# Running the second layer of a spectral convolution as three float32r passes

### Which function is being tuned?

```python
# x: (1, 256, 256, 768) float32; 8 blocks of 96 channels; lam = 0.01
xf = rfft2(x, axes=(1, 2), norm='ortho').reshape(1, 256, 129, 8, 96)
o1 = relu(complex_matmul(xf, w1) + b1)           # per block, 96 -> 96, real and imaginary
o2 = softshrink(complex_matmul(o1, w2) + b2, lam)
out = irfft2(o2.reshape(1, 256, 129, 768), s=(256, 256), norm='ortho') + x
```

### What was edited?

The relu of the first layer is written by ACT as float32r (`hid_hi`). DVE then forms the low part from the same PSUM bank in one operation, max(bank, 0) minus the high part, 96x512 elements (`split_hid`). It stands in the DVE stream behind the W tile's work of the step. The first layer of the next step, which writes that bank again, and the second layer wait for the low part instead of for ACT. The weights are split once at the start. For each half of the rows, the second layer's two float32 matmuls of 192 columns become six float32r matmuls of 192 columns, so twelve in a step in place of four. To make room, the threshold's two buffers are single instead of double, the halves of the forward and inverse W splits share tiles, and `vev` is single.

```diff
+        vmov_hi, vmov_lo = wmov_hi, wmov_lo
-        vev = sb("vev", [128, 2, PAIR])
+        vev = sb("vev", [128, PAIR])
-        hid = sb("hid", [BLOCK + 1, 2, 2, SIDE])
-        above = sb("above", [128, 2, 2, 2 * BLOCK])
-        shrunk = sb("shrunk", [128, 2, 2, 2 * BLOCK])
+        hid_hi = sb("hid_hi", [BLOCK + 1, 2, 2, SIDE], F32R)
+        hid_lo = sb("hid_lo", [BLOCK, 2, 2, SIDE], F32R)
+        above = sb("above", [128, 2, 2 * BLOCK])
+        shrunk = sb("shrunk", [128, 2, 2 * BLOCK])
-        m2 = sb("m2", [BLOCK + 1, NBLOCKS, 3, BLOCK])
+        m2 = sb("m2", [BLOCK + 1, 2, NBLOCKS, 3, BLOCK], F32R)
...
 def layer1(u, b):
                 if i >= 1:
-                    pe.wait_ge(hid_done, u.count(2, b - 1))
+                    pe.wait_ge(hid_lo_done, u.count(2, b - 1))
...
 def layer2(u, b):
-                pe.wait_ge(hid_done, u.count(2, b - 1))
+                pe.wait_ge(hid_lo_done, u.count(2, b - 1))
...
-                    nc.tensor.matmul(bank, hid[:, s, 0, ky], m2[:, blk, 1:3], start=True, stop=False)
-                    mm = nc.tensor.matmul(bank, hid[0:BLOCK, s, 1, ky], m2[0:BLOCK, blk, 0:2],
-                                          start=False, stop=True)
+                    for p, (data, part, bias) in enumerate(((hid_hi, 0, 1), (hid_hi, 1, 1), (hid_lo, 0, 0))):
+                        rows = BLOCK + bias
+                        nc.tensor.matmul(bank, data[0:rows, s, 0, ky], m2[0:rows, part, blk, 1:3],
+                                         start=p == 0, stop=False)
+                        mm = nc.tensor.matmul(bank, data[0:BLOCK, s, 1, ky], m2[0:BLOCK, part, blk, 0:2],
+                                              start=False, stop=p == 2)
...
+            def split_hid(u, b):
+
+                n = 2 * u.first + b
+                dve.wait_ge(hid_hi_done, u.count(2, b))
+                if n >= 3:
+                    dve.wait_ge(l2_mm, u.count(2, b - 2))
+                nc.vector.scalar_tensor_tensor(hid_lo[:, (n - 1) % 2].rearrange("p t y -> p (t y)"),
+                                               l1_bank[0:BLOCK, :], 0.0,
+                                               hid_hi[0:BLOCK, (n - 1) % 2].rearrange("p t y -> p (t y)").bitcast(F32),
+                                               ALU.max, ALU.subtract).then_inc(hid_lo_done, 1)
...
 def unit(g, u, reg):   # DVE
                     if j:
                         inv_step(j, tile)
+                    if 1 <= 2 * (KX * g + u) + b < STEPS + 1:
+                        split_hid(Index(KX * g + u, reg, SPAN), b)
                     k, tile = forward_at(g, u, b, reg, late=0)
                     if k and fwd_split(k):
                         split_fwd(k, tile)
```

More of the change, by code:

```diff
@@ L167, in spectral_conv @@
         wout = sb("wout", [128, 2, 2, 2, PAIR])
-        wmov_hi = sb("wmov_hi", [128, 2, PAIR], F32R)
-        wmov_lo = sb("wmov_lo", [128, 2, PAIR], F32R)
+        wmov_hi = sb("w_hi", [128, 2, PAIR], F32R)
+        wmov_lo = sb("w_lo", [128, 2, PAIR], F32R)
+        vmov_hi, vmov_lo = wmov_hi, wmov_lo
         vmov = sb("vmov", [128, 2, 2, 2, PAIR])
-        vmov_hi = sb("vmov_hi", [128, 2, PAIR], F32R)
-        vmov_lo = sb("vmov_lo", [128, 2, PAIR], F32R)
         xr = sb("xr", [128, 2, 2, 2, 2, GC])
-        vev = sb("vev", [128, 2, PAIR])
+        vev = sb("vev", [128, PAIR])
         vw = sb("vw", [128, 2, 2, PAIR])
@@ L220, in spectral_conv @@
         spec_hi_done, spec_lo_done = sem("spec_hi_done"), sem("spec_lo_done")
-        hid_done = sem("hid_done")
+        hid_hi_done, hid_lo_done = sem("hid_hi_done"), sem("hid_lo_done")
         above_done, shrunk_done = sem("above_done"), sem("shrunk_done")
@@ L281, in vw_of, with vev_of @@
             if j.first >= ALONE and j.slot:
-                return [part[:, :, :, :].rearrange("p v e c -> p (v e c)") for part in (above, shrunk)]
+                return [hf[:, form].rearrange("p v e c -> p (v e c)") for form in range(2)]
             return [vw[:, form].rearrange("p v c -> p (v c)") for form in range(2)]
+        def vev_of(j, form):
+            return pf[:, 0].rearrange("p v e c -> p (v e c)")[:, 0:PAIR] if j.first >= ALONE and form else vev[:, :]
         def vp_of(j):
@@ L621, in inv_even @@
                 if j.first >= 1:
-                    act.wait_ge(vw_done, j.count(2, form - 1))
-                nc.scalar.activation(vev[:, form], inv_bank(j, 2 * form)[:, 0:PAIR], ACT.Copy).then_inc(vev_done, 1)
+                    act.wait_ge(vw_done, j.count(2, form - 1 if j.first > ALONE else form))
+                nc.scalar.activation(vev_of(j, form), inv_bank(j, 2 * form)[:, 0:PAIR], ACT.Copy).then_inc(vev_done, 1)
             def split_fwd(k, tile):
@@ L647, in step @@
                     act.wait_ge(l2_mm, u.count(2, b - 2))
-                    if n >= 5:
-                        act.wait_ge(shrunk_done, u.count(2, b - 4))
-                    nc.scalar.activation(above[:, (n - 3) % 2].rearrange("p e c -> p (e c)"),
+                    if n >= 4:
+                        act.wait_ge(shrunk_done, u.count(2, b - 3))
+                    nc.scalar.activation(above[:, :, :].rearrange("p e c -> p (e c)"),
                                          l2_bank[:, 0:PAIR], ACT.Relu, bias=minus2l[:, 0:1]).then_inc(above_done, 1)
@@ L676, in step @@
                         act.wait_ge(ih_mm, v.count(2, -2))
-                    nc.scalar.activation(shr_hi[:, v.slot, :, blk], shrunk[:, (n - 3) % 2],
+                    nc.scalar.activation(shr_hi[:, v.slot, :, blk], shrunk[:, :, :],
                                          ACT.Copy).then_inc(shr_hi_done, 1)
@@ L683, in step @@
                         act.wait_ge(l2_mm, u.count(2, b - 2))
-                    nc.scalar.activation(hid[0:BLOCK, (n - 1) % 2].rearrange("p t y -> p (t y)"),
-                                         l1_bank[0:BLOCK, :], ACT.Relu).then_inc(hid_done, 1)
+                    nc.scalar.activation(hid_hi[0:BLOCK, (n - 1) % 2].rearrange("p t y -> p (t y)"),
+                                         l1_bank[0:BLOCK, :], ACT.Relu).then_inc(hid_hi_done, 1)
             def unit(g, u, reg):
@@ L759, in prepare_ones @@
                 nc.vector.memset(spec_hi[BLOCK:BLOCK + 1, :, :, :].bitcast(F32), 1.0).then_inc(prepared, 1)
-                nc.vector.memset(hid[BLOCK:BLOCK + 1, :, :, :], 1.0).then_inc(prepared, 1)
+                nc.vector.memset(hid_hi[BLOCK:BLOCK + 1, :, :, :].bitcast(F32), 1.0).then_inc(prepared, 1)
                 steps[0] = 3
@@ L783, in prepare @@
                                                  -1.0, None, ALU.mult))
+                prep(nc.vector.tensor_scalar(raw_m[bias, 1], raw_m[bias, 1], LAMBDA, None, ALU.add))
                 for at, t in ((1, 0), (2, 1)):
-                    prep(nc.vector.tensor_copy(m2[top, :, at], raw2[top, :, :, t]))
-                    prep(nc.vector.tensor_scalar(m2[bias, :, at], raw2[bias, :, :, t], LAMBDA, None, ALU.add))
-                prep(nc.vector.tensor_scalar(m2[top, :, 0], m2[top, :, 2], -1.0, None, ALU.mult))
+                    for rows in (top, bias):
+                        prep(nc.vector.tensor_copy(m2[rows, 0, :, at], raw2[rows, :, :, t]))
+                        prep(nc.vector.tensor_tensor(m2[rows, 1, :, at], raw2[rows, :, :, t],
+                                                     m2[rows, 0, :, at].bitcast(F32), ALU.subtract))
+                for part in range(2):
+                    prep(nc.vector.tensor_scalar(m2[top, part, :, 0], m2[top, part, :, 2].bitcast(F32),
+                                                 -1.0, None, ALU.mult))
                 assert steps[0] == PREPARED
@@ L824, in step @@
                     dve.wait_ge(above_done, u.count(2, b - 2))
[L825 to L828, removed]
+                    if n >= 4:
+                        dve.wait_ge(shr_lo_done, u.count(2, b - 3))
+                    nc.vector.scalar_tensor_tensor(shrunk[:, :, :].rearrange("p e c -> p (e c)"), l2_bank[:, 0:PAIR],
+                                                   0.0, above[:, :, :].rearrange("p e c -> p (e c)"),
                                                    ALU.min, ALU.add).then_inc(shrunk_done, 1)
@@ L839, in step @@
                     v, blk = (u - 1, 0) if b else (u - 2, 1)
-                    nc.vector.tensor_tensor(shr_lo[:, v.slot, :, blk], shrunk[:, (n - 3) % 2],
+                    nc.vector.tensor_tensor(shr_lo[:, v.slot, :, blk], shrunk[:, :, :],
                                             shr_hi[:, v.slot, :, blk].bitcast(F32),
                                             ALU.subtract).then_inc(shr_lo_done, 1)
+            def split_hid(u, b):
[7 more added lines that the diff above has]
+                                               ALU.max, ALU.subtract).then_inc(hid_lo_done, 1)
             def unfold_w(j, form):
@@ L850, in unfold_w @@
                 odd, to = inv_bank(j, 2 * form + 1), vw_of(j)[form]
```

(6 more changed lines are left out.)

### Where does the old version spend its time?

How to read it: one execution, slowest core, us unless ns; L and a number is a source line. 1 busy time by engine, 2 the same in 40 slices (tenths; PEclk the granted TensorE clock), 3 DMA queues, 4 the chain that set the end, 5 groups by cost and what they waited for, 6 DMA issues and landing times.

```text
span 6177.4 us, 125072 instructions
## 1 busy us (share of the span) xinstructions
PE 5766.4 (93%) x33514; PEld 4985.1 (81%) x33514; DVE 4776.8 (77%) x6331; ACT 3601.0 (58%) x7201; POOL 3027.6 (49%) x2404
## 2 busy tenths in 40 slices
PE   5669999999999999999999999999999999997665
PEld 2339999999988888888888888888899999995222
DVE  9996666666577777777777777777688888887666
ACT  2337777777666666666666666666666666663111
POOL 3334454454456666666566666666222222224665
PEclk7779999999999999999999999999999999998666
DMA  7785555555578888888888888888766766768999
GB/s 225 243 253 162 169 173 167 168 174 166 166 235 255 257 256 256 256 250 255 247 254 255 253 256 261 254 255 249 216 208 209 216 211 208 216 212 246 296 292 269
DMA packets 1431307, 1415.90 MB, mean 229 GB/s; under 512 B 115258, under 2 KB 1430722, under 8 KB 1431108
## 3 DMA queue, kind: packets, MB, share of 16 engines
q1 hardware_dynamic: 1338916, 1335.02, 72.4%
q10 hardware_dynamic: 92192, 78.67, 4.0%
HBM read 809.25 MB, written 603.98 MB: 229 GB/s over the span
## 4 chain that ended last, share of the span: by engine, by line
PE 84%; DVE 6%; issue 6%; POOL 3%; DMA 0%; DVEq 0%; SPq 0%; POOLq 0%; ACT 0%; ACTq 0%
PE h_bank L460 15%; PE l_bank L495 11%; PE l_bank L494 11%; PE l_bank L475 8%; PE l_bank L479 6%; PE l_bank L477 6%; PE fwd_bank L526 5%; PE inv_bank L559 5%; PE ih_odd L507 4%; PE ih_even L507 4%; PE l_bank L481 4%; PE inv_bank L563 2%; PE fwd_bank L531 2%; DVE pf L742 2%; DVE wmov L800 1%
## 5 line engine op out<-in xcount | busy, mean ns | idle before, releaser
L742 POOL TENSOR_TENSOR pf<-hf 128x384 f32<-128x384 f32 x744 | 766.7, 1060 | 1272.1 <-DVE wmov L800 1272.1
L933 POOL TENSOR_TENSOR vp<-vw 128x768 f32<-128x768 f32 x220 | 458.9, 2086 | 1411.8 <-DVE vw L852 1411.8
L650 ACT ACTIVATE above<-l_bank,minus2l 128x384 f32<-128x384 f32 x1032 | 599.9, 581 | 895.7 <-PE l_bank L495 895.7
L460 PE MATMUL h_bank<-fh,sin 128*96 128x128 f32 x8256 | 1070.8, 272 | 2.1 <-DMA sin<-s_scratch 2.1
L460 PEld LDWEIGHTS h_bank<-fh,sin 128*96 128x96 f32 x8256 | 1011.1, 162 | 3.4 <-issue 2.7
L494 PE MATMUL l_bank<-m,hid 97*128 97x192 f32 x4128 | 1008.5, 325 | 0.2 <-DVE shrunk L827 0.2
L495 PE MATMUL l_bank<-m,hid 96*128 96x192 f32 x4128 | 1007.5, 325 | 0.0
L833 DVE TENSOR_TENSOR spec_lo<-h_bank,spec_hi 96x512 fp32r<-96x512 f32 x1032 | 708.4, 686 | 296.3 <-ACT spec_hi L657 296.1
L827 DVE SCALAR_TENSOR_TENSOR shrunk<-l_bank,above 128x384 f32<-128x384 f32 x1032 | 573.1, 555 | 459.5 <-ACT above L650 453.2
L475 PE MATMUL l_bank<-spec_hi,m 96*96 96x512 f32 x2064 | 895.5, 434 | 0.0
L494 PEld LDWEIGHTS l_bank<-m,hid 97*128 97x128 f32 x4128 | 746.3, 189 | 140.4 <-issue 0.5
(11 more groups left out here) (100 smaller groups left out, 10922.1 us busy)
## 6 DMA issues: line engine op xcount, KB each, us to landing
sin<-s_scratch SPq DMA_DIRECT2D x1032, 192.0 KB, 3.1
xt<-in_x SPq DMA_DIRECT2D x1024, 192.0 KB, 3.1
xr<-in_x SPq DMA_DIRECT2D x1024, 192.0 KB, 3.6
s_scratch<-sout SPq DMA_DIRECT2D x1016, 192.0 KB
vmov<-s_scratch SPq DMA_DIRECT2D x1016, 192.0 KB, 3.6
s_scratch<-wout SPq DMA_DIRECT2D x886, 192.0 KB, 3.2
out_dram<-yt SPq DMA_DIRECT2D x756, 192.0 KB, 3.6
out_dram<-yt ACTq DMA_DIRECT2D x268, 192.0 KB, 4.5
```

Of the source, the lines that this page charges most:

```text
L460: mm = nc.tensor.matmul(bank, sin[:, slot, tile, cols], fh[:, e, matrix], start=True, stop=True)
L650: nc.scalar.activation(above[:, (n - 3) % 2].rearrange("p e c -> p (e c)"), l2_bank[:, 0:PAIR], ACT.Relu, bias=minus2l[:, 0:1]).then_inc(a ...
L742: last = vec.tensor_tensor(pf[:, form, :, e], hf[:, 0, e], hf[:, 1, e], ALU.add if form == e else ALU.subtract)
```

### How long did it take before?

| What | Value |
|---|---|
| Time, median of 3 runs | 6179.01 us (6177.42 to 6179.66) |
| The profiled execution | 6179.17 us, its span 6177.4 us |
| PE busy, share of the span | 5766.4 us, 93% |
| DVE busy | 4776.8 us, 77% |
| ACT busy | 3601.0 us, 58% |
| Chain that ended last | PE 84%, DVE 6%, issue 6%, POOL 3% |
| 1900 to 2900 us (groups 2 and 3) | PE busy 1000.00, DVE 790.57, ACT 609.29, POOL 626.99, PE clock 1.00 |
| 4500 to 5250 us (group 4) | PE busy 750.00, DVE 629.23, ACT 520.13, POOL 172.44, PE clock 1.00 |
| DVE low part of the spectrum (L833), PSUM source, 96x512 | 1032 times, mean 686 ns |

### Did it help?

Change in run time: +5.8%.

The kernel with the change takes 6536.21 us (6535.36 to 6541.08) against 6178.95 us, 357 us more. The ratio is 1.058, with a 95% interval of 1.0562 to 1.0598. I had predicted 6360 us, range 6270 to 6440: the direction was right, and the loss is nearly twice the one forecast.

A forecast was written before the change was run, and what follows sets the result against it. The prediction took PE, without a gap from 540 to 5300 us, as the bound: 6179 - 20 (matmuls) + 116 (groups 2 and 3) + 75 (group 4) + some 10 (preparation, DVE/POOL interference) gave 6360 us, range 6270 to 6440.

The forecast's parts named there:

- PE has no gap, so any new wait reaches the end.: PE, 540 to 5300 us: no gap, so the second layer's price and any new PE wait both reach the end.
- Twelve narrow matmuls save 0.02 us a step, 20 us in all.: Second layer on PE: twelve matmuls 1.30 us against 1.32 before, saving about 20 us over 1,032 steps.
- The wait is 0.9 us, once in four steps of groups 2 and 3, 116 us.: Next first layer, behind DVE's two unfoldings: PE waits until about 2408.05 instead of starting at 2407.16; 129 rounds.
- The wait in group 4 is 1.1 us in one step of four, 75 us.: First layer behind DVE's addition of x: start put off from 5014.10 to 5015.2, over some 66 rounds.
- The first group stays as it is.: Group 1: it has no step with the unfolding or the addition of x, so it should not change.
- The single buffers are freed in time.: Buffers made single by the change: freed a step ahead of their use.
- -20 + 10 + 116 + 75 = 181: Whole kernel: the 10 is some 10 us for longer preparation and DVE and POOL getting in each other's way.

### Why the prediction had the right direction and half the size

**The main cause** is where the low part of the first layer's output stands in DVE's queue. It is one more DVE pass of 0.68 us, placed behind the unfolding along H or the addition of x, and PE's next first layer waits for it. With the pass moved in front of that work and nothing else altered, the kernel took 6220.53 us in place of 6536.21: this place is worth 316 of the 357 us. With the old float32 matmuls and the wait kept, it took 6515.16 us, 336 us over the kernel before. DVE's load is not the cause: a pass of the same shape that nobody waited for added 26 us to a kernel with the twelve matmuls and no low part (its third pass reads the high part again), though it left DVE busy for 5797 us, more than the 5457 of the kernel with the change.

**"PE has no gap, so any new wait reaches the end."** Right. PE was busy in all of the 4758 us from 541 to 5299 before. With the change it waits for the low part 186 times, 237.7 us in total by the list of its waits, where the kernels compared give 316. Two things fill the difference in part. The list counts from the modelled end of the matmul before: a wait listed with 1.50 us put 2.54 us between the starts of the H transform (2410.87) and of the first layer (2413.41), where the step before has 0.80, so it took 1.74. And PE's clock fell to half behind some of the waits. These are the matmuls behind the first layer in the chain of the kernel with the change, which take 3.47 us where the same ones take 0.53 + 0.65 + 0.65 us at full clock:

```profile
2415.04 0.95 PE ih_odd L513 x3
2415.99 1.28 PE fwd_bank L532 x2
2417.27 1.24 PE inv_bank L565 x2
```

There are eleven such stretches between 541 and 5299 us, so an estimate is 11 x 1.64 = 18 us. The forecast had no term for this.

**"Twelve narrow matmuls save 0.02 us a step, 20 us in all."** Wrong in sign. The change without the low part took 6219.76 us: its steps cost 35 us more, 0.034 us each, and it starts 6 us later. The price per matmul was about right: the estimate was 0.108 us, from six matmuls of that width, and 1.32 us for twelve is 0.11. The eight old records were put too high, at 1.32 us from rounded entries of 0.33, where the chain runs over them in 1.30. A difference of one part in fifty can't be taken from numbers rounded to a hundredth; two starts, far apart, would have given it. These 0.02 us a step are some 20 of the 35 us. The rest stays open, as the single and shared buffers came with the twelve matmuls in every kernel with them. The Trainium skill, page "TensorE: Matmul & The Clock Gate", section "LDWEIGHTS (loading the stationary operand)", says that loading weights takes about their number of columns over 1.2 ns, whatever the rows. By an estimate from that rule twelve loads of 128 columns are 1.28 us, and these traces agree: 192 columns take 0.11 us over 128 weight columns, hardly less than the 0.12 us of 256 columns over 96. From the 0.23 us of 512 columns and the 0.12 of 256 one would expect some 0.09. So the weights seem to set the pace of these narrow float32r matmuls; no run varied the weights alone.

**"The wait is 0.9 us, once in four steps of groups 2 and 3, 116 us."** The mechanism was right and this is the term that was mis-sized most. Groups 2 and 3 take 212 us more with the change than with the same matmuls and no low part, which is 1.64 us in each of the 129 rounds. I had added the new pass to the times of an old schedule. The new schedule often puts POOL's fold ahead of DVE's `shr_lo`, the low part of the thresholded values that DVE forms just before the unfolding: in the round looked at, 0.05 us ahead instead of 0.14 us behind. `shr_lo` then took 1.37 us in place of 0.56, and the listed wait was 1.50 us. It took 1.3 us or more in 83 of 125 rounds, where before it took 0.56 in 123 of 125. With POOL's fold made to start after it, the kernel took 6362.65 us, 174 us less, and all of it in groups 2 and 3. That run moved more than `shr_lo`: the unfolding behind it also took 2.63 us in place of 3.43, so the 174 us are the worth of the order of the two engines, not of this one pass. The Trainium skill, page "SBUF — State Buffer", section "Who interferes with whom", says that a VectorE instruction with two SBUF inputs contends with GpSimd's reads of SBUF. The traces agree: `shr_lo` and the unfolding read two SBUF operands and stretch, while the new low part, which reads one operand from PSUM, took 0.673 to 0.689 us in all its 1,032 runs, though POOL was busy beside it for over 0.3 us in 565 of them.

**"The wait in group 4 is 1.1 us in one step of four, 75 us."** Right in kind and too small: group 4 takes 108 us more with the low part than without, some 1.7 us a round. The wait looked at is listed with 1.44 us. What made it larger is read from one round and no run tried it: DVE started the addition of x level with PE's H transform, where it had been 1.24 us ahead of it before. The forecast had taken DVE's old lead for granted.

**"The first group stays as it is."** Right as to the wait: a step went from 4.640 to 4.683 us, and is 4.683 with the twelve matmuls and no low part too.

**"The single buffers are freed in time."** Right as far as it can be seen: with the low part moved forward the single buffers are all there, and PE has no wait between 541 and 5299 us.

The sum as measured is 35 + 6 + 212 + 108 = 361 us in the profiled executions, whose spans lie 362 us apart (6539.3 and 6177.4); the medians lie 357 apart. I had -20 + 10 + 116 + 75 = 181.

### What carries over to other kernels?

An instruction that a full engine waits for goes ahead of long work in its own engine's queue, as soon as its inputs are there: the same pass cost nothing measurable in one place (6220.53 us against 6219.76 without it) and 316 us in another. A wait worked out by adding a pass to the old trace keeps the old order of the engines; here both such waits came out too small, 116 us for 212 and 75 for 108. Look for passes of two engines that start within a few tenths of a microsecond of each other, since a small shift can change their order. Before splitting a narrow matmul into cheap passes, take the price of a matmul with the same weight columns and the same moving columns from the trace, from starts that lie far apart.

### What did the runs show of the hardware?

- Which of POOL and DVE starts first decides which one is stretched. DVE's `shr_lo`, 0.56 us when it started 0.14 us before POOL's fold, took 1.37 us when it started 0.05 us after it; the first operation of POOL's fold took 1.27 us in the first case and 1.00 in the second.
- A DVE pass of 96x512 elements took at most 0.69 us with one operand from PSUM, and up to 1.55 us with both from SBUF.
- After some of the new waits TensorE fell to half its clock for a few microseconds. In the kernel with the change, the stretch behind the wait of 1.50 us has a granted clock of 0.51, the lower of the two levels (1.2 GHz); four stretches of this kind lie between 1900 and 2900 us, among some 42 waits. Between 541 and 5299 us there are eleven. In the kernel before, in the one with the low part moved forward and in the one without it, in which PE never waits there, the clock is 1.00 in all of that time. The inverse tile's two matmuls took 1.24 us in the stretch, against 0.65 elsewhere. The windows view of it (PE, PEld, DVE, ACT and POOL busy, then the clock, DMA share, GB/s):

```profile
2414.90:2418.40 3.50, 3.50 (x9) 2.29 (x8) 0.84 (x1) 1.08 (x2) 0.00 (x0) 0.51 0.00 0
```

The first layer between the wait and this stretch ran at full pace, and most waits had no such stretch behind them; DMA moved nothing in it. Why only some of the waits are followed by it stays open.
